# Sampling: the pick axis as even and odd column planes, broadcast by DMA and compared on VectorE; shares and signs multiplied in once a pair

**Trace summary.** The page is one execution under the profiler, slowest core; times in us unless marked ns, Lnnn a source line. Parts: engine busy times, 40 slices in busy tenths (PEclk is TensorE's granted clock), DMA queues, the critical chain, the costliest instruction groups (busy, mean ns, idle before and its releaser), DMA issues. The chain is left out here.

```text
span 3430.7 us, 48327 instructions; the slowest of 8 cores (3398.5 to 3430.7 us)
## 1 busy us (share of the span) xinstructions
PE 2628.0 (77%) x18320; PEld 1257.3 (37%) x18320; DVE 1431.6 (42%) x2408; ACT 1345.2 (39%) x1768; POOL 884.5 (26%) x1256
## 2 busy tenths in 40 slices
PE   3799999969899934443444638888888888888869
PEld 2688888857644411111111102222222222222212
DVE  8266556546110010000003335555555566666642
ACT  6222212221223200000000227777777777777740
POOL 3111111110000000000001225555555555555532
PEclk9999999979999976776767869999999999999989
DMA  3110111145499967887888950000000111111111
GB/s 99 32 47 33 35 34 32 59 126 169 111 296 286 283 140 157 135 135 139 132 120 96 180 154 17 22 22 21 23 21 21 27 29 30 33 29 30 30 43 51
DMA packets 257502, 298.13 MB, mean 87 GB/s; under 512 B 118020, under 2 KB 180504, under 8 KB 252632
## 3 DMA queue, kind: packets, MB, share of 16 engines
q1 hardware_dynamic: 194296, 185.75, 21.4%
q10 hardware_dynamic: 55808, 87.04, 13.4%
q0 software_dynamic: 7168, 22.26, 1.9%
HBM read 237.28 MB, written 53.50 MB: 85 GB/s over the span
## 5 line engine op out<-in xcount | busy, mean ns | idle before, releaser
L1759 ACT ACTIVATE smp_away<-smp_t 128x1024 int32<-128x1024 f32 (+1 forms) x1056 | 984.9, 1019 | 280.2 <-PE smp_t L1669 255.1
L1770 DVE SCALAR_TENSOR_TENSOR smp_picked<-smp_away,smp_line 128x512 f32<-128x512 int32 x1024 | 657.4, 683 | 518.9 <-PE smp_line L1703 518.9
L1858 POOL TENSOR_SCALAR smp_near<-smp_away 128x512 f32<-128x512 int32 (+1 forms) x1056 | 637.4, 612 | 609.2 <-PE smp_line L1703 502.4
L1703 PE MATMUL smp_line<-smp_near,ready_image 64*64 64x512 f32 (+1 forms) x4352 | 547.6, 575 | 24.2 <-DVE smp_picked L1770 24.2
L1665 PE MATMUL smp_t<-ready_coords,ready_spread 64*64 64x512 bf16 x2048 | 367.7, 395 | 159.0 <-ACT smp_away L1759 104.5
L1669 PE MATMUL smp_t<-ready_coords,ready_spread 64*64 64x512 bf16 x2048 | 367.6, 395 | 0.0
L294 PE MATMUL att_proj<-feats_coarse,att_w_coarse 128*128 128x512 f32 x768 | 306.1, 399 | 20.0 <-POOL att_w_fine L480 20.0
L1665 PEld LDWEIGHTS smp_t<-ready_coords,ready_spread 64*64 64x64 bf16 x2048 | 92.6, 104 | 614.9 <-ACT smp_away L1759 538.7
L296 PE MATMUL att_proj<-feats_fine,att_w_coarse 128*128 128x512 f32 x768 | 300.2, 391 | 0.0
L295 PE MATMUL att_proj<-feats_coarse,att_w_fine 128*128 128x512 f32 x768 | 299.8, 390 | 0.0
L1253 ACT ACTIVATE off_sign<-off_raw,off_bias 128x64 bf16<-128x64 f32 x8 | 2.5, 315 | 748.9 <-PE off_raw L1232 672.3
(11 more groups left out here) (202 smaller groups left out, 2730.1 us busy)
## 6 DMA issues: line engine op xcount, KB each, us to landing
win_slots<-in_Wv_w_dram SPq DMA_DIRECT2D x64, 1024.0 KB
exp_w<-in_Wout_w_dram ACTq DMA_DIRECT2D x16, 2048.0 KB
window_w<-in_Wout_w_dram ACTq DMA_DIRECT2D x14, 2048.0 KB
planes<-off_out ACTq DMA_DIRECT2D x8, 1536.0 KB, 19.2
ready_coords<-planes SPq DMA_DIRECT2D x256, 48.0 KB
attended<-exp_y SPq DMA_DIRECT2D x128, 66.0 KB, 16.9
off_x_in<-attended SPq DMA_DIRECT2D x8, 1056.0 KB
ln_x<-in_tokens_dram SPq DMA_DIRECT2D x16, 512.0 KB
```

Of the source, the lines that this page charges most:

```text
L1703: last = pe.matmul(line[half * SIDE:(half + 1) * SIDE, 0:n], image[slot][i * SIDE:(i + 1) * SIDE, :], rhs, start=True, stop=True)
L1759: act.activation(away[step % AWAY_RING][:, :, 0:n], t_ps[s][:, :, 0:n], ACT.Abs, scale=ONE).then_inc(away_done, 1)
L1770: dve.scalar_tensor_tensor(to, by, ONE, line, ALU.subtract, ALU.mult).then_inc(picked_done, 1)
L1858: pool.tensor_scalar(near[w % X_RING][:, 0:n], away[step % AWAY_RING][:, 0, 0:n], -1.0 / ONE, 1.0, ALU.mult, ALU.add).then_inc(weight_done, 1)
```

**Timings so far.**

| | before |
|---|---|
| median of 3 runs | 3566.57 us (3459.33 to 3573.06) |
| the profiled execution | 3432.47 us, span 3430.7 us |
| spans of the eight cores | 3398.5 to 3430.7 us |
| PE busy | 2628.0 us (77%) |
| DVE busy | 1431.6 us (42%) |
| ACT busy | 1345.2 us (39%) |
| POOL busy | 884.5 us (26%) |
| DMA moved | 298.13 MB, mean 87 GB/s |
| granted TensorE clock, mean per core | 0.914 to 0.918 |

**Computes.**

```python
off = conv(x, W_ref) + b_ref          # per channel: 4 fields of offsets, each (row, column)
sym = 2.0 * center - off
offs = concatenate([off, zeros, sym], axis=-2)        # 9 places per channel
coords = offs + base
# bilinear sampling of the channel's own 64 x 64 image, zero outside
x0, y0 = floor(ix), floor(iy); wx, wy = ix - x0, iy - y0
samp = g(y0, x0)*(1-wy)*(1-wx) + g(y0, x0+1)*(1-wy)*wx + g(y0+1, x0)*wy*(1-wx) + g(y0+1, x0+1)*wy*wx
out = einsum('bhwck,ck->bhwc', samp, W_ws) + b_ws + x
```

**Patch.** In the sampling stage the second axis (the pick axis) is no longer spread by TensorE, taken absolute by ScalarE and multiplied by VectorE. The stage before computes for every pixel the even and the odd column that a pick falls between, as two BF16 planes, and one FP32 plane of shares. The planes of picks are loaded from DRAM with a broadcast, each row to 32 partitions, and VectorE compares them with the partition's own column number and multiplies by the line in the same operation. A tile of the line step now holds 512 pixels of both halves of the image (16 double tiles a pair in place of 32 tiles), and both tiles of spread coordinates carry the same axis. The fold gives sums and differences of the two parities; once a pair VectorE multiplies them by the shares, a matmul with a constant 0/1 matrix (`gather`) joins them, and VectorE multiplies by a mask made from the signs. GpSimd also orders the image's columns by parity, makes that mask, and handles the edge row in the stage before. The buffers of sampling are laid out anew: three single banks for the spread, two pairs of banks for the lines, rings of 4. The samples are stored with 4 large transfers a pair in place of 16 small ones.

The core of the diff:

```diff
 in offset_planes
-        SLOTS, IN_SLOTS = 3, 2
+        SLOTS, IN_SLOTS = 2, 2
...
+            def whole_pairs(n):
+                act.wait_ge(at_done, n + 1)
+                since(act, even_done, n - 1)
+                act.activation(rounded[n % 2][:], at[n % 2][:], ACT.Identity, bias=whole[:, 0:1], scale=0.5
+                               ).then_inc(rounded_done, 1)
+
+            def share(n):
+                act.wait_ge(apart_done, n + 1)
+                act.activation(share_out[slot(n)][:, cols(n)], apart[n % 2][:], ACT.Abs).then_inc(share_done, 1)
...
+            def even(n):
+                dve.wait_ge(rounded_done, n + 1)
+                dve.tensor_scalar(out[slot(n)][:, PICKS_AT, cols(n)], rounded[n % 2][:], -WHOLE, None, ALU.add
+                                  ).then_inc(even_done, 1)
...
+            def odd(n):
+                dve.wait_ge(apart_done, n + 1)
+                dve.scalar_tensor_tensor(out[slot(n)][:, PICKS_AT + 1, cols(n)], apart[n % 2][:], 0.0,
+                                         out[slot(n)][:, PICKS_AT, cols(n)], ALU.is_ge, ALU.add).then_inc(odd_done, 1)
...
 in Ready
+    def picks_of(self, q, m, at):
 
         b, c = images(q)
+        return [(self.picks[m][:, i, :], at.picks[b.start + i, c * FIELD + m].rearrange("h t x -> (h t) x").unsqueeze(1)
+                 .broadcast_to([SPANS * PARITIES, SIDE // PARITIES, SPAN_PIX])) for i in range(PAIR)]
...
 in sample_and_weigh
-        SEQ = list(range(TILES - GROUP)) + [EDGE, CENTRE] + list(range(TILES - GROUP, TILES))
+        SEQ = [*range(9), EDGE, *range(9, 12), CENTRE, *range(12, DOUBLES)]
...
-        AHEAD = 6
-        AWAY_RING, X_RING, LINE_RING = 10, 6, 3
+        AHEAD = 3
+        T_BANKS, AWAY_RING, NEAR_RING, LINES = 3, 4, 4, 2
...
                     if after:
 
-                        last = SEQ.index((m + 1) * CHUNKS - 1)
-                        sp.wait_ge(spread_done, q * STEPS + (last + 1))
-                        load(ready.coords_of(q + 1, m, planes), coords_loaded[m])
+                        last = q * STEPS + SEQ.index((m + 1) * SPAN_TILES - 1)
+                        sp.wait_ge(spread_done, last + 1)
+                        load(ready.coords_of(q + 1, m, at), coords_loaded[m])
+                        sp.wait_ge(picked_done, (last + 1) * PAIR)
+                        load(ready.picks_of(q + 1, m, at), picks_loaded[m])
...
-                for half in range(2):
-                    pe.matmul(t[half * SIDE:(half + 1) * SIDE, 0, :], spread[0:XROW, 0, half * SIDE:(half + 1) * SIDE],
-                              pixels[0:XROW, at * n:(at + 1) * n], start=True, stop=True)
-                for half in range(2):
-                    k = at - i + half
-                    last = pe.matmul(t[half * SIDE:(half + 1) * SIDE, 1, :], spread[XROW:FULL, 0, i * SIDE:(i + 1) * SIDE],
-                                     pixels[XROW:FULL, k * n:(k + 1) * n], start=True, stop=True)
+                    pixels = coords[m][:].rearrange("p (r g w) -> p r (g w)", r=PHASES, w=SIDE)
+                    for half, t in enumerate((a, b)):
+                        rows = slice(half * XROW, (half + 1) * XROW)
+                        last = pe.matmul(t[:], spread[rows, 0, :], pixels[rows, :, j * n:(j + 1) * n], start=True, stop=True)
...
+            def join_step(q, line):
+
+                pe.wait_ge(product_done, q + 1)
+                return pe.matmul(line[:], gather[:], product[:], start=True, stop=True)
...
-                act.activation(away[step % AWAY_RING][:, :, 0:n], t_ps[s][:, :, 0:n], ACT.Abs, scale=ONE).then_inc(away_done, 1)
+                for half, t in enumerate((a, b)):
+                    act.activation(to[:, half, :], t[:], ACT.Abs, scale=ONE).then_inc(away_done, 1)
...
-                    pick(picked[(tile - 1 + i) % (2 * GROUP)][:], away[(step - 1 + i) % AWAY_RING][:, 1, :],
-                         line_ps[(first + i) % LINE_RING][:])
+                    dve.scalar_tensor_tensor(
+                        picked[(PAIR * tile + i) % (2 * GROUP)][:].rearrange("p (r x) -> p r x", r=PHASES),
+                        picks[m][:, i, :].rearrange("p (r x) -> p r x", r=PHASES)[:, :, j * n:(j + 1) * n], column[:, 0:1],
+                        lines[i][:].rearrange("p (r x) -> p r x", r=PHASES), ALU.is_equal, ALU.mult).then_inc(picked_done, 1)
...
+                dve.tensor_tensor(product[:], value_ps[:], share[slot][:], ALU.mult).then_inc(product_done, 1)
```

More of the change, by code:

```diff
@@ L1333, in _, with edge, part2 @@
                                         ).then_inc(strips_loaded, 16)
[L1334 to L1337, removed]
-                pool.wait_ge(rest_done, n + 1)
-                pool.tensor_tensor(out[slot(n)][:, 1:SIDES:PARTS, cols(n)], rest[n % RING][:],
-                                   zero[:].unsqueeze(2).broadcast_to([FULL, 2, COLS]), ALU.add).then_inc(part2_done, 1)
+            for t, value in ready.cleared:
+                pool.memset(t, value).then_inc(cleared, 1)
+            def edge(g):
+                n = g * UNITS
+                s, o, line = n % 2, edge_out[g % SLOTS], slice(0, SIDE)
+                dist = pick_dist[s][:, line]
+                pool.wait_ge(first_dist_done, g + 1)
+                pool.tensor_scalar(o[:, 0, :], dist, 0.0, None, ALU.add).then_inc(edge_link, 1)
+                pool.wait_ge(edge_link, g * 3 + 1)
+                pool.tensor_tensor(edge_rest[:], dist, o[:, 0, :], ALU.subtract).then_inc(edge_link, 1)
+                pool.wait_ge(edge_link, g * 3 + 2)
+                pool.tensor_scalar(o[:, 1, :], edge_rest[:], 0.0, None, ALU.add).then_inc(edge_link, 1)
+                pool.wait_ge(edge_link, g * 3 + 3)
+                pool.tensor_tensor(o[:, 2, :], edge_rest[:], o[:, 1, :], ALU.subtract).then_inc(edge_done, 1)
+            def part2(n):
+                pool.wait_ge(rest_done, n + 1)
+                pool.tensor_scalar(out[slot(n)][:, 1, cols(n)], rest[n % 2][:], 0.0, None, ALU.add).then_inc(part2_done, 1)
+            for n in range(TOTAL + 1):
+                if n:
+                    part2(n - 1)
+                if n < TOTAL and n % UNITS == 0:
+                    edge(n // UNITS)
 PAIR = 2
@@ L1369, in weighed_early, with __init__ @@
     return OWN_CH * per_channel - (per_channel + 1)
+class Coordinates:
+    def __init__(self, dram):
+        self.planes = dram("planes", (PARTS, SPANS, BATCH, FIELDS, SPAN_PIX), BF16)
+        self.picks = dram("picks", (BATCH, FIELDS, SPANS, PARITIES, SPAN_PIX), BF16)
+        self.edges = dram("edges", (2, PARTS, BATCH, FIELDS, SIDE), BF16)
+        self.signs = dram("signs", (BATCH, FIELDS, PIX), BF16)
+        self.shares = dram("shares", (BATCH, FIELDS, PIX))
 class Ready:
@@ L1379, in __init__ @@
         FULL = nc.NUM_PARTITIONS
-        self.coords = [sb(f"coords{m}", [FULL, PIX], BF16) for m in range(FIELD)]
+        self.coords = [sb(f"coords{m}", [FULL, SPAN_PIX], BF16) for m in range(FIELD)]
+        self.picks = [sb(f"picks{m}", [FULL, PAIR, SPAN_PIX], BF16) for m in range(FIELD)]
         self.spread = sb("spread", [FULL, 2, FULL], BF16)
-        self.fold = sb("fold", [FULL, FIELD * PIX // COLS // GROUP, QUARTER])
+        self.fold = sb("fold", [FULL, FOLD_GROUPS, QUARTER])
         self.fold_edge = sb("fold_edge", [FULL, 2, PAIR, QUARTER])
+        self.gather = sb("gather", [FULL, FULL])
+        self.column = sb("column", [FULL, 1])
         self.centre_w = sb("centre_w", [FULL, SIDE])
@@ L1387, in __init__ @@
         self.edge_coords = [sb(f"edge_coords{s}", [FULL, FIELD * SIDE], BF16) for s in range(2)]
-        self.side = sb("side", [FULL, COLS], BF16)
+        self.share = [sb(f"share{s}", [FULL, COLS]) for s in range(2)]
+        self.sign = [sb(f"sign{s}", [FULL, COLS], BF16) for s in range(2)]
+        self.kind = sb("kind", [FULL, 1])
         self.sums = sb("sums", [FULL, FULL])
@@ L1401, in image_of, with coords_of @@
+        self.cleared = [*((t, 0.0) for t in zeros), *((t[:], 1.0) for t in self.share)]
     def image_of(self, q, own):
-        return [(self.image[q % 2][i * SIDE:(i + 1) * SIDE, :], own[q * PAIR + i, 1:1 + SIDE, 1:1 + SIDE]) for i in range(PAIR)]
-    def coords_of(self, q, m, planes):
+        return [(self.image[q % 2][:], own[q * PAIR:(q + 1) * PAIR, 1:1 + SIDE, 1:1 + SIDE])]
+    def coords_of(self, q, m, at):
         b, c = images(q)
-        return [(self.coords[m][row:row + DATA, :], planes[first:first + PARTS, b, c * FIELD + m, :])
-                for row, first in ((0, PARTS), (XROW, 0))]
@@ L1411, in edges_of @@
-    def edges_of(self, q, planes):
+        return [(self.coords[m][h * XROW:h * XROW + DATA, :], at.planes[:, h, b, c * FIELD + m]) for h in range(SPANS)]
+    def picks_of(self, q, m, at):
         b, c = images(q)
-        return [(self.edge_coords[q % 2][row + part * PAIR:row + (part + 1) * PAIR, :].rearrange("b (m x) -> b m x", x=SIDE),
-                 planes[first + part, b, c * FIELD:(c + 1) * FIELD, 0:SIDE])
```

(149 more changed lines are left out.)

445 lines of the change are left out of this document (245 added, 200 removed).

**Estimate beforehand.** ScalarE was taken to pace the sampling stage at 39.1 us a pair; 30 us would save about 290. From 3567, minus 290 plus 20 gave 3297 us; a lower profiled start (3432) made 3220 likeliest, range 3090 to 3330.

**Outcome.** Slower: a run takes 15.4% more time than it did.

| | before | changed |
|---|---|---|
| median | 3434.2 us (10 runs) | 3977.85 us (10 runs) |
| lowest | 3423.11 us | 3950.93 us |
| ratio of the times | 1 | 1.154, 95% interval 1.148 to 1.160 |
| the profiled execution | 3432.47 us | 4019.08 us |
| sampling stage, first to last `smp_away` | 1255 us (core 6) | 1708 us (core 5) |

The changed kernel is slower by 15%; 3220 us was forecast. In some executions the cores of one die or of both run at a lower granted clock and take longer, in the changed kernel's profiled one cores 0 to 3 (0.819 against 0.839 of cores 4 to 7), so ratios are of the undisturbed executions alone, and stage times of the whole kernel are read on core 5 (span 3913.6 us). The sampling stage itself takes 1707 us on core 1 and 1708 us on core 5.

A forecast was written before the change was run, and what follows sets the result against it.

The forecast's parts named there:

- the rate of the broadcast: Sampling stage, DMA queue: 4.2 MB a pair at the weights' rate, about 300 GB/s, takes 14 us.
- the cautious case: Sampling stage: broadcast at the later stage's 134 GB/s takes 31 us a pair, sets the pace, still saves over 200 us.
- The way in which it might have ended slower: Sampling stage: repeated row reads on eight cores get two thirds of 134 GB/s; 47 us a pair, about 3840 us; slower 0.06.
- its start at 3567 us: Whole kernel: the time before the change from which the forecast subtracted 290 us and added 20 us.
- ScalarE as the old limit, and its relief: Sampling stage: ScalarE sets the old pace of 39.1 us a pair; its work falls from 33 to some 18 us.
- Thirty us a pair from the compute engines: Sampling stage: TensorE and VectorE alternate, neither full, 30 us a pair; 32 x 9.1 us saves about 290 us.
- Plus 20 us in the offset stage: Offset stage: five more VectorE operations per unit, 55 us of work mostly hidden, and a longer first load; plus 20 us.
- Waits of GpSimd behind the broadcast: Sampling stage: GpSimd waiting for rows queued behind the broadcast may cost some us a pair.

**Why the prediction was wrong.**

**The main cause.** The new load of the pick planes, 4.2 MB a pair as a broadcast of each row to 32 partitions, runs on 4 of the 16 DMA engines, because its source is written as 4 rows outside and 32 copies inside. In the changed kernel exactly four packets are under way in 74% of the time, and the broadcast moves 84 GB/s, where the pair at 30 us would have needed 4.2 MB / 30 us = 140. With the same bytes cut into transfers whose outer dimension is 32, the kernel took 3495 us beside 3537 us of the kernel before on that chip, 0.992 of it in place of 1.154. With an outer dimension of 2 it took 5355 us beside 3460, and exactly two packets were under way in 82% of the time. The sampling stage grew from 1255 to 1708 us, 453 of the 515 us between the spans of the two cores compared (3398.5 and 3913.6 us); the stage ahead of it grew by 69. The Trainium skill, page DMA: Bandwidth & Descriptors, section "Why a DMA increments its semaphore by 16 and not by 1", says that a transfer uses the largest number of engines, at most 16, that divides the outermost dimension (of those above 1) of both its sides. By that rule 4 rows onto 128 partitions get 4 engines, and 2 rows onto 64 get 2. The traces agree: shares of 0.253 and 0.14 of the sixteen, and 98 and 55 GB/s in all.

**The step that failed: the rate of the broadcast.** The prediction took it from the weights, 81 MB in 400 us at a share of 67%, "about 300 GB/s" and 14 us a pair, and as the cautious case 134 GB/s and 31 us. Scaling a rate by the share assumes that the new transfer spreads over the engines as the old one did. At the measured 84 GB/s it took 50 us, as only four engines moved it. The form of the transfer, four outer rows, stood in the diff, and the number to scale was the rate of one busy engine. An estimate from the weights' own rows, 81 MB / 400 us / (0.67 x 16) = 19 GB/s an engine, gives 76 GB/s for four and 55 us a pair; measured were 21 GB/s an engine and pairs of 53.4 us.

**The way in which it might have ended slower** had nearly the right size (89 GB/s, 47 us a pair, 3840 us) for the wrong reason, and that was luck. It blamed repeated reads of a row by eight cores. With 128 different rows in each transfer on the same four engines the ratio was 1.151 against 1.154; with the repeats kept and the outer dimension at 32 it was 0.992. Part of the nearness comes from its start at 3567 us, the median of three runs; from the 3434 us of ten runs the same 47 us a pair give about 3710 us. It got a chance of 0.06, far too little for a term that could set the pace.

**ScalarE as the old limit, and its relief: right.** Its busy time fell from 1345 to 953 us in the whole kernel, and its tile of 128x512 takes 595 ns, 19 us for the 32 of a pair, against 33 us before.

**Thirty us a pair from the compute engines: a little low.** Without the broadcast a pair took 32.5 us, TensorE busy 98%. The sum had TensorE at 28 us and expected neither it nor VectorE to be full. TensorE was full, as far as the profile shows it, in which the ends of matmuls are modelled. The steps that wait for no transfer show where the rest lies; here 2419 to 2423 us of the changed kernel on core 5 in order of time (start, duration, idle before in brackets):

```profile
2419.02 0.39 PE L1783 MATMUL smp_t<-ready_coords,ready_spread 64*128 64x512 bf16 x2
2419.16 2.75 DVE L1924 SCALAR_TENSOR_TENSOR smp_picked<-ready_picks,ready_column,smp_line 128x512 f32<-128x512 bf16 x4 [0.93 <-PE smp_line L1822]
2419.28 1.05 POOL L1992 TENSOR_SCALAR smp_near<-smp_away 128x1024 f32<-128x1024 int32 x1 [1.29 <-ACT smp_away L1883]
...
2419.34 1.09 PE L1822 MATMUL smp_line<-smp_near,smp_columns 64*64 64x512 f32 x8
...
2420.36 1.07 PE L1832 MATMUL smp_value_ps<-smp_picked,ready_fold 128*32 128x512 f32 x8
...
2421.36 0.39 PE L1783 MATMUL smp_t<-ready_coords,ready_spread 64*128 64x512 bf16 x2
...
2421.67 1.09 PE L1822 MATMUL smp_line<-smp_near,smp_columns 64*64 64x512 f32 x8
...
2422.83 2.75 DVE L1924 SCALAR_TENSOR_TENSOR smp_picked<-ready_picks,ready_column,smp_line 128x512 f32<-128x512 bf16 x4 [0.93 <-PE smp_line L1822]
```

Two steps repeat every 3.67 us (2419.16 to 2422.83), 29.4 us for 16 steps; in each such time VectorE works 2.75 us and waits 0.93. TensorE goes from one matmul group to the next after 1.02 us (line), 1.00 us (fold) and 0.32 us (spread). Line and fold make 24.3 us a pair, as the prediction had them (25 us); the spread makes 5 us, and the edge and centre steps with the joining the last 3.1 us, where the prediction had 3 us for spreading and joining together. From 39.2 to 32.5 us is worth 214 us in 32 pairs, not 290. This term alone would have moved the forecast to about 3300 us.

**Plus 20 us in the offset stage: too low, 69 us.** The first `smp_away` starts at 2088.1 us on core 5 after the change and at 2019.6 us on core 6 before, while the convolution of that stage starts at 1835.4 and 1836.4 us. The prediction counted VectorE's operations, 55 us of work; VectorE's busy time in the stage rose from 58 to 76 us only. The waits of the stage (1835 to 2030 us, core 5) show ScalarE instead, which waits for its own stores to land. In the kernel before, ScalarE has no wait on a DMA in this stage:

```profile
ACT off_first_sign L1268 <- DMA edges<-off_edge_out: 119.6, 4, 34.9
PE off_raw L1248 <- DVE off_across_dist L1343: 82.9, 4, 28.6
```

A group of images is now stored with 16 transfers from two buffers in place of 5 from three; no run separated the two, so this cause is argued and not shown. The size fits the run without the broadcast, which gained 4% only: 214 us less 69 us is 145 us, and 4.0% of 3537 us is 141.

**Waits of GpSimd behind the broadcast: right, and larger than "some us".** From pair 17 on GpSimd needs the sample rows of an earlier unit once a pair, and their load stands in the same queue. The time from one ordering of the columns to the next, in us a pair:

| the broadcast | pairs 1 to 16 | pairs 17 to 30 |
|---|---|---|
| left out after the first pair | 32.5 | 32.7 |
| outer dimension 32 | 32.5 | 40.6 |
| outer dimension 4 (the changed kernel) | 50.4 | 58.1 |
| outer dimension 2 | 90.1 | 97.8 |

The number of engines sets the first column. The second adds nearly 8 us wherever the broadcast is on the queue; with the outer dimension of 32 GpSimd waited 7.8 us a pair for the sample rows, without the broadcast 1.8 us. In 15 pairs these 8 us are nearly the whole difference between 3495 and 3381 us. No run moved the load to another place in the queue.

The range, 3090 to 3330 us, left room for a broadcast of 31 us a pair at the most, and those 31 us, too, came from a rate of transfers that spread over more than four engines.

**What to carry to other kernels.**

Before a new transfer is priced, look at the outermost dimension of both sides: a broadcast of a few rows to 128 partitions, written rows outside, used as many engines as rows, and cutting it into one transfer a row (32 copies as the outer dimension) moved the same kernel from 1.154 to 0.992 of the time before. In these profiles a DMA share that was flat at a quarter, or near an eighth, while every compute engine waited, was a full set of few engines and not idle DMA. The small loads that stood behind in the same queue showed the longest waits. For the image that was an effect of the broadcast's rate alone and went with it; for the sample rows 8 us a pair remained on all engines. Compare a share with the number of engines that the transfers can use before you call DMA slack.

**What the runs showed of the hardware that was not expected.**

- Reading one row of 4 KB 32 times was as fast as reading 32 different rows: 98 GB/s in all in both, at shares of 0.253 and 0.254.
- A busy DMA engine does more when few of them work. A packet of 4 KB lasts 159 ns (median) with two engines and with four, and 222 ns with sixteen. Rate / share / 16 says the same: 25 GB/s with two engines (55 / 0.14), 24 with four (98 / 0.253) and 17 with sixteen (154 / 0.57).
- TensorE's granted clock, as a share of 2.4 GHz, was 1.00 in the sampling stage without the broadcast (TensorE 98% busy), 0.83 with four engines (74% busy) and 0.70 with two (45% busy); the last two are means of stretches at 2.4 and at 1.2 GHz. Where it was 0.83 the mean of a line matmul is 695 ns, where it was 1.00 it is 613 ns. No run shows that this cost lengthened the stage, in which the broadcast set the pace.
